# The first step of a fused attention and expert kernel, reordered

## The edit

SyncE loads the output weight wc third, in place of the positions and lengths, which ScalarE now loads behind the first rows, in place of wc. TensorE does the first scores directly behind the first keys (and the first move of the keys out of PSUM), and only then the first values, the two means, the second transposes and the second keys. The masks are made in five parts of 1, 3, 4, 4 and 4 batches, behind steps -1 to 3, in place of four parts of 4. VectorE centres wc and gw behind the first score minima of step 0, in place of the end of step -1.

```diff
--- before.py
+++ after.py
@@ -69,6 +69,7 @@
 CR = 4
 RR = 4
 IR = 4
+BANDS = [(0, 1), (1, 4), (4, 8), (8, 12), (12, 16)]
 MB = 4
 
 GROUPS = [[b, b + 1] for b in range(0, NB, 2)]
@@ -461,8 +462,7 @@
 
             sp.dma_start(wa[:, :, :], wa_d).then_inc(s_wa, 16)
             load_cx(0)
-            sp.dma_start(cond[:, :], cond_d.rearrange("(a n) -> a n", a=1).to_broadcast([P, NB])).then_inc(s_pos, 16)
-            sp.dma_start(leni[:, :], len_d.rearrange("(a n) -> a n", a=1).to_broadcast([P, NB])).then_inc(s_pos, 16)
+            sp.dma_start(wc[:, :, :], wc_d).then_inc(s_wc, 16)
             for b in range(1, CR):
                 load_x(b)
                 load_cx(b)
@@ -635,7 +635,8 @@
         @block.scalar
         def _(act):
             act.dma_start(rows_of(0), x_v[:, 0, :, :]).then_inc(s_x[0], 16)
-            act.dma_start(wc[:, :, :], wc_d).then_inc(s_wc, 16)
+            act.dma_start(cond[:, :], cond_d.rearrange("(a n) -> a n", a=1).to_broadcast([P, NB])).then_inc(s_pos, 16)
+            act.dma_start(leni[:, :], len_d.rearrange("(a n) -> a n", a=1).to_broadcast([P, NB])).then_inc(s_pos, 16)
             act.dma_start(gw[:, :, :], gate_d).then_inc(s_gw, 16)
 
             def high(e):
@@ -853,15 +854,16 @@
                 link(dve, dve.tensor_tensor(last[:, :], last[:, :], lenf[:, :], ALU.min), s_mask, 3)
 
             def outside(c):
-                part_of = slice(c * MB, (c + 1) * MB)
-                place_in = lidx[:, :].unsqueeze(1).to_broadcast([P, MB, L])
-                dve.tensor_tensor(low_side[:, :, :], place_in,
-                                  first[:, part_of].unsqueeze(2).to_broadcast([P, MB, L]), ALU.is_lt)
+                part_of = slice(*BANDS[c])
+                wide_by = BANDS[c][1] - BANDS[c][0]
+                place_in = lidx[:, :].unsqueeze(1).to_broadcast([P, wide_by, L])
+                dve.tensor_tensor(low_side[:, 0:wide_by, :], place_in,
+                                  first[:, part_of].unsqueeze(2).to_broadcast([P, wide_by, L]), ALU.is_lt)
                 link(dve, dve.tensor_tensor(bias[:, part_of, :], place_in,
-                                            last[:, part_of].unsqueeze(2).to_broadcast([P, MB, L]), ALU.is_gt),
+                                            last[:, part_of].unsqueeze(2).to_broadcast([P, wide_by, L]), ALU.is_gt),
                      s_mask, 4 + 3 * c)
-                link(dve, dve.tensor_tensor(bias[:, part_of, :], bias[:, part_of, :], low_side[:, :, :], ALU.max),
-                     s_mask, 5 + 3 * c)
+                link(dve, dve.tensor_tensor(bias[:, part_of, :], bias[:, part_of, :], low_side[:, 0:wide_by, :],
+                                            ALU.max), s_mask, 5 + 3 * c)
                 link(dve, dve.tensor_scalar(bias[:, part_of, :], bias[:, part_of, :], OUTSIDE, None, ALU.mult),
                      s_mask, 6 + 3 * c)
 
@@ -1156,6 +1158,12 @@
                                                      scale=rstd[:, (a - 1) % RR, j:j + 1], scalar=BIG,
                                                      op0=ALU.add, op1=ALU.min, accum_out=tmin[:, j:j + 1])
                     t.then_inc(s_t, 1)
+                if s == 0:
+                    dve.wait_ge(s_mean, 2)
+                    dve.tensor_tensor(wc[:, DC:2 * DC, :], wc[:, DC:2 * DC, :],
+                                      wmean.unsqueeze(1).to_broadcast([P, DC, D]), ALU.subtract).then_inc(s_wcc, 1)
+                    dve.tensor_tensor(gw[:, :, :], gw[:, :, :], gmean.unsqueeze(1).to_broadcast([P, DC, NE]),
+                                      ALU.subtract).then_inc(s_gwc, 1)
                 if route:
                     best_score(r)
                 if number:
@@ -1263,12 +1271,7 @@
                 if s == -1:
                     masks()
                     outside(0)
-                    dve.wait_ge(s_mean, 2)
-                    dve.tensor_tensor(wc[:, DC:2 * DC, :], wc[:, DC:2 * DC, :],
-                                      wmean.unsqueeze(1).to_broadcast([P, DC, D]), ALU.subtract).then_inc(s_wcc, 1)
-                    dve.tensor_tensor(gw[:, :, :], gw[:, :, :], gmean.unsqueeze(1).to_broadcast([P, DC, NE]),
-                                      ALU.subtract).then_inc(s_gwc, 1)
-                elif 0 <= s < NB // MB - 1:
+                elif 0 <= s < len(BANDS) - 1:
                     outside(s + 1)
 
             for s in range(-1, NB):
@@ -1524,10 +1527,26 @@
                             mm = pe.matmul(psSE[:, j, 0:L], hT[:, a % 2, j, c, :], kn[:, c, :],
                                            start=c == 0, stop=c == DC - 1)
                     mm.then_inc(s_s, 1)
+                if s == 0:
+                    pe.wait_ge(s_kn, 1)
+                    pe.wait_ge(s_wc, 16)
+                    for c in range(DC):
+                        mm = pe.matmul(psV[0:L, :], cx[:, 0, c, :], wc[:, c, :], start=c == 0, stop=c == DC - 1)
+                    mm.then_inc(s_v, 1)
+                    pe.wait_ge(s_wc, 16)
+                    for c in range(DC):
+                        mm = pe.matmul(wmean, part[:, :], wc[:, DC + c, :], start=c == 0, stop=c == DC - 1)
+                    mm.then_inc(s_mean, 1)
+                    pe.wait_ge(s_gw, 16)
+                    for c in range(DC):
+                        mm = pe.matmul(gmean, part[:, :], gw[:, c, :], start=c == 0, stop=c == DC - 1)
+                    mm.then_inc(s_mean, 1)
                 if here(n):
                     if s == -1:
                         turn_rows(0)
                         pe.wait_ge(s_wac, 3)
+                    if s == 0:
+                        turn_rows(n)
                     pe.wait_ge(s_cx[n % CR], landed_cx(n))
                     pe.wait_ge(s_kn, room(n, 1))
                     pe.wait_ge(s_vg, room(n, 1))
@@ -1536,19 +1555,10 @@
                             mm = pe.matmul(psK[:, m, :], wa[:, c, m * P:(m + 1) * P], cx[:, n % CR, c, :],
                                            start=c == 0, stop=c == DC - 1)
                     mm.then_inc(s_k, 1)
-                    if s >= 0:
+                    if s >= 1:
                         turn_rows(n)
                 if g is not None:
                     number(g)
-                if s == -1:
-                    pe.wait_ge(s_wc, 16)
-                    for c in range(DC):
-                        mm = pe.matmul(wmean, part[:, :], wc[:, DC + c, :], start=c == 0, stop=c == DC - 1)
-                    mm.then_inc(s_mean, 1)
-                    pe.wait_ge(s_gw, 16)
-                    for c in range(DC):
-                        mm = pe.matmul(gmean, part[:, :], gw[:, c, :], start=c == 0, stop=c == DC - 1)
-                    mm.then_inc(s_mean, 1)
                 if here(a):
                     pe.wait_ge(s_wcc, 1)
                     pe.wait_ge(s_th, room(a, 1))
@@ -1557,7 +1567,7 @@
                             pe.matmul(psO[:, j, 0:D], hT[:, a % 2, j, c, :], wc[:, DC + c, :], start=c == 0, stop=False)
                 if here(o):
                     new_rows(o)
-                if here(n):
+                if here(n) and n >= 1:
                     pe.wait_ge(s_kn, after(n))
                     for c in range(DC):
                         mm = pe.matmul(psV[0:L, :], cx[:, n % CR, c, :], wc[:, c, :], start=c == 0, stop=c == DC - 1)
```

## The computation

```python
def xcond(ctx, h, src_len, p_t, W_a, W_c):          # h = layernorm(x)
    attn_start = jnp.maximum(p_t - WINDOW, 0.0)
    attn_end = jnp.minimum(p_t + WINDOW, src_end)
    mask = (idx[None, :] < attn_start[:, None]) | (idx[None, :] > attn_end[:, None])
    score = jnp.einsum('nqh,hk,nlk->nql', h, W_a, ctx)
    score = jnp.where(mask[:, None, :], -1000000000.0, score)
    align = jax.nn.softmax(score, axis=2) * jnp.exp(-(idx[None, :] - p_t[:, None]) ** 2 / DEV_POW)[:, None, :]
    context = jnp.einsum('nql,nlh->nqh', align, ctx)
    return jnp.tanh(jnp.concatenate([context, h], axis=2) @ W_c.T)

x = x + xcond(ctx_1024, layernorm(x), len, cond, W_a, W_c)
x = x + experts(layernorm(x), w12, w3, gate_w)      # top 2 of 8, silu(h1) * h2, weighted sum
```

## Where the time went without the edit

| | |
|---|---|
| median of 3 runs | 468.17 us (467.85 to 468.98) |
| the profiled execution | 468.26 us, span 466.4 us |
| TensorE busy | 450.3 us, 97% |
| VectorE busy | 345.9 us, 74% |
| ScalarE busy | 280.6 us, 60% |
| GpSimd busy | 213.5 us, 46% |
| chain that ended last, by engine | PE 88%, DVE 7%, DMA 1%, ACT 1%, issue 1% |

### Its profile

How to read it: one execution, slowest core, us unless ns; L and a number is a source line. 1 busy time by engine, 2 the same in 40 slices (tenths; PEclk the granted TensorE clock), 3 DMA queues, 4 the chain that set the end, 5 groups by cost and what they waited for, 6 DMA issues and landing times.

```text
span 466.4 us, 11091 instructions
## 1 busy us (share of the span) xinstructions
PE 450.3 (97%) x3500; PEld 432.4 (93%) x3500; DVE 345.9 (74%) x922; ACT 280.6 (60%) x529; POOL 213.5 (46%) x184
## 2 busy tenths in 40 slices
PE   5999999999999998999999999999999999999994
PEld 5898999999899998999999999999999999998883
DVE  5898787778888888676777677677767767766871
ACT  2556556556676656665666666566666656666771
POOL 3122676678657486524333422432342244255842
PEclk9999999999999999999999999999999999999998
DMA  7786778986343485523523442353244234223413
GB/s 237 251 278 168 277 251 290 311 292 202 107 138 103 69 246 130 103 48 50 91 39 58 74 68 48 51 88 51 48 72 71 48 51 80 36 37 61 56 22 36
DMA packets 39688, 55.21 MB, mean 118 GB/s; under 512 B 4432, under 2 KB 35280, under 8 KB 38608
## 3 DMA queue, kind: packets, MB, share of 16 engines
q1 hardware_dynamic: 25776, 35.49, 24.6%
q0 software_dynamic: 13296, 18.23, 23.1%
q10 hardware_dynamic: 560, 0.79, 0.5%
HBM read 29.44 MB, written 25.05 MB: 117 GB/s over the span
## 4 chain that ended last, share of the span: by engine, by line
PE 88%; DVE 7%; DMA 1%; ACT 1%; issue 1%; POOLq 0%; SPq 0%; ACTq 0%; DVEq 0%
PE psY L1687 19%; PE psHa L1664 19%; PE psHb L1664 19%; PE psO L1557 5%; PE psO L1581 3%; PE psX L1647 3%; PE psSE L1524 2%; PE psR L1609 2%; PE psKV L1536 2%; PE psKV L1563 2%; PE psHb L1701 2%; PE psHa L1701 2%; PE psY L1750 2%; DMA leni<-length 1%; PE psX2T L1599 1%
## 5 line engine op out<-in xcount | busy, mean ns | idle before, releaser
L598 POOL DMA_INDIRECT out_rows<-yb,meta x71 | 115.6, 1628 | 174.8 <-ACT yb L762 135.7
L1110 DVE TENSOR_TENSOR stage<-w,stage 128x1024 fp32r<-128x1024 f32 x70 | 85.7, 1225 | 31.7 <-ACT stage L734 31.3
L1664 PE MATMUL psHb<-xt,stage 128*128 128x256 f32 x768 | 99.7, 286 | 0.4 <-ACT th L713 0.4
L1664 PE MATMUL psHa<-xt,stage 128*128 128x256 f32 x768 | 97.7, 283 | 1.0 <-DVE xt L1100 1.0
L1687 PE MATMUL psY<-w,ht 128*128 x768 | 97.8, 283 | 0.7 <-DVE ht L1120 0.4
L1664 PEld LDWEIGHTS psHa<-xt,stage 128*128 128x128 f32 x768 | 94.4, 192 | 1.2 <-DVE xt L1100 1.2
L1687 PEld LDWEIGHTS psY<-w,ht 128*128 128x128 f32 x768 | 94.5, 192 | 1.1 <-issue 1.1
L1664 PEld LDWEIGHTS psHb<-xt,stage 128*128 128x128 f32 x768 | 93.9, 191 | 0.5 <-issue 0.5
L571 POOL DMA_INDIRECT expert_rows<-x,idx x64 | 65.1, 1017 | 37.1 <-DVE idx L996 21.4
L734 ACT ACTIVATE stage<-w 128x1024 fp32r x70 | 74.0, 1059 | 6.9 <-issue 2.9
L1116 DVE TENSOR_TENSOR sil<-sil,psHb 128x512 f32<-128x512 f32 x32 | 22.0, 687 | 43.1 <-ACT sil L749 43.1
(11 more groups left out here) (204 smaller groups left out, 634.6 us busy)
## 6 DMA issues: line engine op xcount, KB each, us to landing
xb<-expert_rows SPq DMA_DIRECT2D x32, 272.0 KB, 3.5
w<-w_experts SPq DMA_DIRECT2D x8, 1024.0 KB, 7.6
w<-w_experts SPq DMA_DIRECT2D x8, 512.0 KB, 5.4
out_rows<-x SPq DMA_DIRECT2D x16, 256.0 KB, 3.1
x<-x_in SPq DMA_DIRECT2D x15, 256.0 KB, 4.2
expert_rows<-tail SPq DMA_DIRECT2D x9, 272.0 KB, 3.4
cx<-context SPq DMA_DIRECT2D x16, 120.0 KB, 4.0
out_rows<-yb,meta POOLq DMA_INDIRECT x71, 4.2
```

What stands on the lines that cost most here:

```text
L598: pool.indirect_dma_start(out_d, bass.IndirectOffsetOnAxis(ap=meta[:, k % MR, h, NE:NE + 1].bitcast(I32), axis=0), yb[:, k % 2, h, :], Non ...
L1110: dve.tensor_tensor(staged(j, h)[:, 1, :, :], w12[:, ds(e, 1), :, h * PAIR:(h + 1) * PAIR].rearrange("p a b c -> p (a b) c"), staged(j, h) ...
L1664: mm = pe.matmul(psH[h][:, m, side, :], stage[h][:, wpart, 2 * c + side, m * P:(m + 1) * P], xt2[:, j % 2, xpart, c, :], start=n == 0, sto ...
```

## Measured

The kernel needs nearly the same time, 0.44% more.

The changed kernel takes 470.46 us (median of six runs, 469.89 to 471.0) beside 468.42 us before: 1.0044 times as long, 95% interval 1.0031 to 1.0057, or 2.04 us slower. The span of the profiled execution went from 466.4 to 468.2 us.

A forecast was written before the change was run, and what follows sets the result against it. TensorE, busy 97% of the span from the first transposes on, was taken to bound the kernel. 468.17 + 0.1 (start) + 0.6 (fifth mask) gave about 468.8 us, 8 in 10 between 466.9 and 470.4.

The forecast's parts named there:

- the start: First step: first scores wait for ScalarE to move the keys out of PSUM (0.47 us elsewhere); in sum about +0.1 us.
- The wait for the centring: First output matmuls waited 0.20 us for VectorE's centring of the output weight; no more than that 0.20 us comes back.
- Earlier rows: First rows may land a little earlier without wc behind them; if some 1 us, 466.7 us (faster: 0.2).
- The fifth mask: Behind step 3, one more four-batch mask delays score minima; normalised weights end at 46.4 us, wanted at 45.6: +0.6 us.

## Afterwards

### Why the prediction was wrong

The prediction was 468.8 us with a range of 466.9 to 470.4; the kernel took 470.46 us, 2.04 us more than before where 0.6 to 0.7 were forecast.

**The main cause.** In the new order TensorE has to wait 0.46 us, right behind the first key projection, until ScalarE has moved the keys out of PSUM. At that moment TensorE, which began at 4.86 us, still runs at half rate. With the wait it stays there until 12.21 us, in the kernel before, without it, until 8.90 us (the trace's clock records begin there, with the full clock). So the first scores and values take 2.06 and 1.91 us in place of 1.05 and 1.10, and the second batch's scores begin 1.51 us late. Putting that wait alone into the kernel before made it 1.6 us slower (470.01 us); filling it, in the changed kernel, with two matmuls whose result nobody uses brought 1.8 of the 2.04 us back (468.69 us), as the full clock then began at 8.49 us and the second scores came 0.35 us sooner than before the change. By the trace the late start is 1.51 of 2.09 us, about three quarters of the loss.

**The step that failed** is the start, put at "about +0.1 us"; it cost 1.51. The prediction saw the wait and even its length: it took 0.47 us from a like wait later in the kernel, and 0.46 was measured. What it did not ask is what a wait costs at that place. The wait of 0.47 us from which it copied the price (TensorE waiting for eT, at 16.6 us before and 18.1 us after) comes after the rise to full rate, and the matmuls that follow it take 1.13 us in both kernels. The early one costs itself and about 1.6 us more of slow matmuls. That is read from the kernel before with the wait alone added: its first output matmuls came 1.79 us late, although the 0.20 us of waiting for the centring was gone and TensorE began 0.10 us sooner in that execution, so 2.09 us were lost, 0.46 of them the wait and 1.63 the slow matmuls. A sign of the slow start was in the trace of before: the first key projection took 2.06 us, the same eight matmuls one step later 1.12. That a wait would lengthen the slow stretch could not be read there.

**The wait for the centring**: 0.20 us was to come back, and it did: TensorE has no wait there any more, also not where the filled wait brings it to its first output matmuls as early as 12.79 us. That a faster VectorE brings nothing beyond that was right. VectorE was not ready "about 1 us sooner", though, but 0.25 us (12.03 us in place of 12.28), as the positions came later; and with a first mask of four batches in the new order and the wait filled, TensorE waited 1.06 us for the centring.

**Earlier rows** were to offset part of the wait, some 0.17 us (0.47 - 0.20 - 0.1), which no row had shown. They did not come: the first transposes began at 4.86 us, before at 4.76. The positions, moved behind the rows on ScalarE's queue, were ready at 8.69 us, not sooner than the 8.21 of before. Behind its first mask and score minima VectorE stood idle for 1.43 us anyway, so the later positions cost nothing and the later rows 0.10 us.

**The fifth mask** was forecast at +0.6 us in step 4 and cost 0.58: the mask needs 2.4 us of VectorE, which had 0.37 us to spare in front of the score minima and 0.86 us more in front of the row slots, so TensorE had to wait for the normalised weights. Mechanism and size were right; with four masks the same stretch took 30.23 us, as before the change (30.24), against 30.82.

**What stays open**: how long a wait has to be, and where in the slow stretch, to put off the rise. Only one length (0.46 us) at one place was tried. The rise itself moves by up to 1.1 us from kernel to kernel: it came at 7.80, 8.49 and 8.90 us in the three kernels without the wait, and at 12.21, 12.56 and 12.90 us in the three with it. The two groups do not touch, and adding or filling the wait moves a kernel from one to the other, so the wait decides; where in its group a kernel falls was not explained. Each kernel was traced once: the kernel before took 467.59 to 469.92 us in 21 runs, the one with the wait filled 467.78 to 470.05 us in ten, and whether the rise came late in their slowest runs too is not shown.

### What to carry to other kernels

A wait of TensorE in its first microseconds can cost more than its length (here 0.46 us of waiting cost 1.6 us): check in the trace whether the same matmuls run slower there than one step later, and if so keep TensorE at work without a break until they run at full rate, with independent work if there is any and with throwaway matmuls if not. Look with care at an order that puts a consumer directly behind its producer at the start, where no other batch covers the wait. When work is cut into more parts to shorten the first, look at the step where the last part now falls: here the fifth mask cost 0.58 us in a step that had 0.37 us to spare.

### What the hardware showed that was not expected

- A single wait of 0.46 us, put alone into the kernel before, where TensorE is otherwise busy from 4.66 us on, kept it at half rate some 3.7 us longer (matmuls of 256 columns every 0.43 us; the full clock begins at 12.56 us instead of 8.90). A wait of 0.47 us after the rise, at 16.6 us in the kernel before, left the matmuls behind it at full rate (1.13 us). Before its rise TensorE had been at work without a break, in the three kernels without the wait since its first matmul, in the three with it since the wait's end.
- The granted clock in the profile's windows reads 1.00 before the rise too (from 10 to 11 us 1.00 with 4 matmuls and with 9), because the trace has no clock record for that time; the first record begins at the rise. The Trainium skill, page "TensorE: Matmul & The Clock Gate", section "Seeing it yourself", warns that the recorded clock events have been seen to be unreliable. Here they agree with the matmuls: in all six traces the first record begins where the matmuls double their rate, and only the column misleads.
- Two useless matmuls made a kernel that TensorE bounds 1.8 us faster.
